# Spiking neurons: a count of charge levels in place of five membrane steps

**Trace summary.** One profiled execution on the slowest core, in us unless ns is written; L12 is line 12 of the kernel. 1 busy time (PEld: TensorE's weight loads), 2 busy tenths in 40 slices (PEclk: granted clock), 3 DMA queues, 4 the chain that ended last, 5 costly groups with the idle time before them and its releaser, 6 DMA issues. The chain is left out here.

```text
span 2045.1 us, 65858 instructions
## 1 busy us (share of the span) xinstructions
PE 1890.7 (92%) x28992; PEld 1625.4 (79%) x28992; DVE 1260.8 (62%) x1514; ACT 867.8 (42%) x1078; POOL 909.0 (44%) x856
## 2 busy tenths in 40 slices
PE   6999999999999999999999999999997964699774
PEld 3988888888989888888889898888886853578664
DVE  4466584848475665748484756657474435642888
ACT  3444453545354444535453544445342313234341
POOL 0284453627272644536272726445363013434562
PEclk9999999999999999999999999999999985799887
DMA  5201120202020101201010201011013010222331
GB/s 198 79 4 32 43 72 3 72 3 71 3 72 3 71 29 45 72 3 72 3 71 3 72 3 71 28 47 72 2 64 111 4 32 2 78 73 103 113 123 53
DMA packets 42254, 106.09 MB, mean 52 GB/s; under 512 B 18944, under 2 KB 18944, under 8 KB 41984
## 3 DMA queue, kind: packets, MB, share of 16 engines
q1 hardware_dynamic: 41984, 101.79, 14.0%
HBM read 95.62 MB, written 6.16 MB: 50 GB/s over the span
## 5 line engine op out<-in xcount | busy, mean ns | idle before, releaser
L356 POOL TENSOR_TENSOR fold<-fold,prob 128x256 f32<-128x256 f32 (+1 forms) x704 | 673.1, 956 | 55.2
L76 PE MATMUL ring<-y_parts,wk_s 128*128 128x402 f32 (+1 forms) x3072 | 609.2, 351 | 3.7 <-PEq L129 3.7
L76 PE MATMUL ring<-wv_s,y_parts 128*128 128x512 f32 (+1 forms) x2496 | 598.3, 397 | 0.0
L76 PEld LDWEIGHTS ring<-y_parts,wk_s 128*128 128x128 f32 x3072 | 552.8, 189 | 19.7 <-issue 6.1
L76 PEld LDWEIGHTS ring<-wv_s,y_parts 128*128 128x128 f32 (+1 forms) x2496 | 455.0, 184 | 113.4
L350 POOL TENSOR_TENSOR fold<-prob 128x256 f32<-128x256 f32 x64 | 62.8, 982 | 753.7 <-ACT prob L393 753.7
L370 ACT ACTIVATE k_sb<-ring 128x402 f32<-128x402 f32 (+1 forms) x256 | 129.5, 506 | 376.5 <-PE ring L76 376.5
L506 DVE TENSOR_TENSOR prob<-prob,diag 128x1024 f32<-128x1024 f32 (+1 forms) x192 | 273.6, 1477 | 9.1 <-ACT diag L389 9.1
L383 ACT ACTIVATE prob<-s_ps 128x1536 f32<-128x1536 f32 (+1 forms) x128 | 199.9, 1562 | 142.9 <-PE s_ps L623 142.9
L393 ACT ACTIVATE prob<-prob 128x1024 f32<-128x1024 f32 (+1 forms) x192 | 205.7, 1121 | 1.0 <-DVE prob L506 1.0
L623 PEld LDWEIGHTS s_ps<-q_sb,k_sb 32*64 32x64 f32 x13312 | 157.2, 130 | 40.6 <-issue 39.9
(11 more groups left out here) (143 smaller groups left out, 1709.8 us busy)
## 6 DMA issues: line engine op xcount, KB each, us to landing
y_raw<-yT SPq DMA_DIRECT2D x48, 804.0 KB, 6.1
f_raw<-w_ffn SPq DMA_DIRECT2D x48, 512.0 KB, 3.3
y_raw<-yT SPq DMA_DIRECT2D x16, 792.0 KB, 9.4
p_x<-x SPq DMA_DIRECT2D x2, 1024.0 KB, 6.9
q_scratch<-p_x SPq DMA_DIRECT2D x4, 512.0 KB, 2.6
q_sb<-q_scratch SPq DMA_DIRECT2D x16, 128.0 KB, 6.9
x_sb<-x SPq DMA_DIRECT2D x4, 512.0 KB, 8.3
out<-x_sb SPq DMA_DIRECT2D x8, 256.0 KB, 3.2
```

Of the source, the lines that this page charges most:

```text
L76: mm = pe.matmul(out, left(a, c), right(b, c), start=(c == 0 and n == 0), stop=(c == DC - 1 and n == 2))
L356: pool.tensor_tensor(acc[0:m], acc[0:m], prob[0:m, i, t, :], ALU.add).then_inc(sum_step, 1)
```

**Old kernel.**

| | before |
|---|---|
| median of 3 runs | 2051.09 us (2047.29 to 2052.15) |
| the profiled execution | 2046.93 us, its span 2045.1 us |
| granted TensorE clock, mean of the span | 0.963 |
| PE, PEld, DVE, ACT, POOL busy | 1890.7, 1625.4, 1260.8, 867.8, 909.0 us |
| PE busy, 1806 to 1889 us (group 1 of tiles) | 82.39 of 83.00 us, granted clock 1.00 |
| PE busy, 1889 to 1961 us (group 2) | 54.28 of 72.00 us, clock 0.88, DVE busy 60.48, POOL 40.12 |
| PE busy, 1961 to 1985 us (group 3 begins) | 17.57 of 24.00 us, clock 0.88, DVE busy 21.18, POOL 13.64 |
| PE busy, 1985 to 2025 us (group 3 ends) | 32.06 of 40.00 us, clock 0.90, DVE busy 36.49, POOL 17.51 |
| DVE busy, 2025 to 2045 us (end) | 16.50 of 20.00 us, 28 operations |

**Task.**

```python
x = x + cross_attention(layernorm(x), ctx)
x = x + self_attention(layernorm(x))
# feed-forward, BETA 0.9, THRESHOLD 1.0, 5 steps, no norm ahead of it
h = jnp.square(jax.nn.relu(jnp.einsum('bsd,fd->bsf', x, W_fc)))      # 2048 hidden
y = jnp.einsum('bsf,df->bsd', h, W_proj)
def step(mem, _):
    reset = spike_fn(mem - THRESHOLD)            # spike_fn(u) = (u > 0)
    mem_new = BETA * mem + y - reset * THRESHOLD
    return mem_new, spike_fn(mem_new - THRESHOLD)
_, spks = jax.lax.scan(step, jnp.zeros_like(y), None, length=5)
x = x + jnp.sum(spks, axis=0) / 5
```

**Change tried.** For a constant charge the number of spikes in five steps never falls as the charge grows. `spike_levels` runs on the host and finds, by bisection, the five charges above which a first, second, ... fifth spike falls. VectorE then compares y with each level and adds up the results: five operations and one for the residual, six per tile instead of 14. A block takes at most two of them instead of three. The last two tiles are read from PSUM directly, and ScalarE's copy of them is gone; their counts lie in a free part of `context.w_raw`, no longer in the raw weights' buffer, so VectorE waits there for the last sums (`y_part`) and not for the last weight split (`w_lo`).

```diff
@@ -66,6 +66,28 @@
     if at == KEYS:
         at -= RING
     return at - 1 if at > KEYS else at
+
+
+def spike_levels(steps, beta, threshold=1.0):
+
+
+    def count(charge):
+        mem, spikes = 0.0, 0
+        for _ in range(steps):
+            mem = beta * mem + charge - threshold * (mem > threshold)
+            spikes += mem > threshold
+        return spikes
+
+    levels = []
+    for n in range(steps):
+        low, high = 0.0, 2.0 * threshold
+        while True:
+            mid = (low + high) / 2
+            if mid in (low, high):
+                break
+            low, high = (mid, high) if count(mid) <= n else (low, mid)
+        levels.append(low)
+    return levels
 
 
 def three_passes(pe, out, left, right):
@@ -1133,8 +1155,9 @@
     LAST_TILES = GROUPS[-1]
     BANKS = [(0, 1, 2, 3), (0, 1), (2, 3)]
     ALL = len(GROUPS) * FB
-    OPS = 3 * (STEPS - 1) + 2
-    PER_BLOCK = 3
+    LEVELS = spike_levels(STEPS, BETA)
+    OPS = STEPS + 1
+    PER_BLOCK = 2
     RAW, WS, AS, HS, HB = 4, 5, 2, 4, 4
     HALF = OutputAndNorm.HALF
     AHEAD = 2
@@ -1156,7 +1179,6 @@
         y_sb = context.rows.rearrange("p (t d) -> p t d", t=TT)
         acc = context.w_raw
         w_in = [sem(f"f_w_in{n}") for n in range(RAW)]
-        state = w_raw[:].rearrange("p r (h d) -> p (r h) d", d=D)
         bo_in = sem("bo_in")
         w_hi, w_lo, h_full, relu_ok, sq_ok, h_hi, h_lo = (sem("f_w_hi"), sem("f_w_lo"), sem("f_h_full"), sem("f_relu"),
                                                           sem("f_sq"), sem("f_h_hi"), sem("f_h_lo"))
@@ -1222,7 +1244,7 @@
                     act.activation(relu[:, n % AS, 0:w], h_ps[n % HB][:, 0:w], ACT.Relu).then_inc(relu_ok, 1)
                 if n >= 1:
                     high(n - 1)
-                if n % FB == AHEAD - 1 and n >= FB or n == ALL:
+                if n % FB == AHEAD - 1 and n >= FB:
                     group = n // FB - 1
                     act.wait_ge(y_part, (group + 1) * FB)
                     for t, k in zip(GROUPS[group], BANKS[group]):
@@ -1232,22 +1254,14 @@
 
         @block.vector
         def _(dve):
-            def neuron(t, k, acc):
-
-
-                y, (m0, m1, charge, total) = y_sb[:, t, :], (acc[:, n, :] for n in range(4))
-                step = (k - 1) // 3
-                old, new = (y if step == 0 else (m0, m1)[(step - 1) % 2]), (m0, m1)[step % 2]
+            def neuron(t, k, y, total):
+
                 if k == 0:
-                    return dve.tensor_scalar(total, y, 1.0, None, ALU.is_gt)
-                if k == OPS - 1:
+                    return dve.tensor_scalar(total, y, LEVELS[0], None, ALU.is_gt)
+                if k == STEPS:
                     return dve.scalar_tensor_tensor(x_sb[:, t, :], total, 1.0 / STEPS, x_sb[:, t, :],
                                                     ALU.mult, ALU.add)
-                if k % 3 == 1:
-                    return dve.scalar_tensor_tensor(charge, old, BETA, y, ALU.mult, ALU.add)
-                if k % 3 == 2:
-                    return dve.scalar_tensor_tensor(new, old, 1.0, charge, ALU.is_gt, ALU.subtract, reverse1=True)
-                return dve.scalar_tensor_tensor(total, new, 1.0, total, ALU.is_gt, ALU.add)
+                return dve.scalar_tensor_tensor(total, y, LEVELS[k], total, ALU.is_gt, ALU.add)
 
             def spikes(q):
 
@@ -1256,7 +1270,7 @@
                     dve.wait_ge(spike, q)
                 if k == 0:
                     dve.wait_ge(y_out, t + 1)
-                neuron(t, k, acc).then_inc(spike, 1)
+                neuron(t, k, y_sb[:, t, :], acc[:, 0, :]).then_inc(spike, 1)
                 if k == OPS - 1:
                     dve.wait_ge(spike, q + 1)
                     dve.sem_inc(done, 1)
@@ -1304,14 +1318,12 @@
                 spikes(q)
 
 
-            dve.wait_ge(w_lo, ALL)
+            dve.wait_ge(y_part, ALL)
             q = OPS * LAST_TILES[0]
             for k in range(OPS):
                 for j, t in enumerate(LAST_TILES):
-                    if k == 0:
-                        dve.wait_ge(y_out, t + 1)
                     dve.wait_ge(spike, q - 1)
-                    neuron(t, k, state[:, 4 * j:4 * j + 4]).then_inc(spike, 1)
+                    neuron(t, k, y_ps[BANKS[-1][j]][:], acc[:, 1 + j, :]).then_inc(spike, 1)
                     q += 1
             for j in range(len(LAST_TILES)):
                 dve.wait_ge(spike, q - 1 + j)
```

**Effect.** Run time went down by 1.5%.

| | before | after |
|---|---|---|
| median | 2050.39 us (2047.29 to 2052.15, 4 runs) | 2017.38 us (2016.07 to 2022.12, 4 runs) |
| ratio of the runs | 1 | 0.9845, 95% interval 0.9829 to 0.9861 |
| the profiled execution, its span | 2046.93, 2045.1 us | 2022.12, 2020.3 us |
| granted TensorE clock, mean of the span | 0.963 | 0.964 |
| first `project` of block 16 starts | 1889.97 us | 1892.91 us |

The kernel became 33 us faster by the medians. The two profiled executions lie only 24.8 us apart: that of before was quicker than each of its four timed runs, that of after was the slowest of its four and reached block 16 about 3 us later, in stages that the change leaves alone. So the traces are best compared by stretch. The 32 short blocks (16 to 47, of 256 tokens) lost 17.8 us and the end lost 9.9 us.

The account below looks back on a forecast made before the run. In feed-forward blocks, GpSimd's weight split, the low part and VectorE's neuron operations add up, stalling TensorE; the end lies fully on the chain. Gains 10.8 + 11.5 + 9.6 + 0.6 = 32.5 us give about 2019 us, range 2011 to 2027.

Parts of the forecast that it names:

- Neuron operations stop TensorE because they wait for GpSimd: Feed-forward, from about 1889 us: VectorE operations on SBUF do not finish while GpSimd splits a weight block; TensorE idled 3.37 us.
- The prediction's sum for an old block: Short feed-forward blocks: GpSimd's 2.4 us, the low part and three neuron operations add up instead of overlapping; 4.54 us per block.
- Blocks without neuron work go to about 2.9 us: Feed-forward: of ten blocks left without neuron operations, seven fall from 4.54 to about 2.9 us, 11.5 us less.
- Blocks with two operations lose 0.60 us each against three, 10.8 us over 18: Feed-forward, tiles 0 to 5: 18 blocks each lose one neuron operation of 0.60 us, 10.8 us less.
- The blocks together, 22.3 us: Feed-forward blocks: 10.8 us from 18 blocks losing one operation plus 11.5 us from seven blocks left with none.
- The total of 32.5 us: Whole kernel: gains of 10.8 + 11.5 us in the blocks and 9.6 + 0.6 us behind the last matmul.
- The end, 9.6 + 0.6 us: Behind the last matmul: 28 operations at 0.60 us become 12, 9.6 us less; no wait for ScalarE's first copy, about 0.6 us.
- The way to slower, TensorE's clock at its lower level all along: Both short groups: 32 blocks at 5.66 us, 181 instead of 136 us, ending near 2086 us; slower by over 0.3%: 0.01.

**Why the prediction came out right, and which of its terms was off.**

The prediction was 2019 us (2011 to 2027), against a measured 2017.38 us. The main cause of the outcome: the change takes VectorE operations out of blocks in which they and GpSimd's subtraction of a weight block keep each other from running, and halves the chain behind the last matmul. (A block is 128 hidden units; the short blocks, of 256 tokens, are 16 to 47 of the 48, and it is in these that VectorE also works on neurons.) With the new count put into the blocks alone the kernel gained 20.1 us by the ratio; with it put at the end alone, 9.8 us. Point by point:

- **Neuron operations stop TensorE because they wait for GpSimd.** Right, and shown twice. One reading was loose: the old kernel's operation of 2.49 us, said to end with GpSimd's, ended 0.54 us behind it (1910.25 against 1909.71 us), so it did nearly all its 0.68 us of work after the subtraction. The prediction's sum for an old block holds: GpSimd's 2.40, the low part of the hidden values 0.41 and three operations at 0.60 us make 4.61 us, and 4.58 us were measured. With GpSimd's subtraction cut from 1024 to 128 columns the old kernel took 2000.4 us and the changed one 1988.3 us. The short blocks took 87.9 and 86.7 us, so that the change's gain within them, 17.8 us in the traces of the whole kernels, shrank to 1.2 us. With whole subtractions but the charges of tiles 4 and 5 read from PSUM and not copied by ScalarE, the last 16 blocks fell from the changed kernel's 53.4 to 41.8 us, of which the dropped copies can account for 3.3 at most. The Trainium skill states the rule (SBUF — State Buffer, Who interferes with whom): a VectorE instruction with two SBUF inputs contends with a GpSimd instruction that reads SBUF, one with at most one SBUF input outside the 2-port modes does not, and the one that starts second blocks until the first ends. The traces agree on both sides: 2.49 us with both inputs in SBUF, 0.68 us with one in PSUM, each under a running subtraction.
- **Blocks without neuron work go to about 2.9 us.** Right: 2.82 us, TensorE's own pace, although the low part then takes 1.70 us in many of them because it waits for GpSimd. That wait fits in TensorE's slack.
- **Blocks with two operations lose 0.60 us each against three, 10.8 us over 18.** This is the term that was mis-sized. In the first short group the old kernel's blocks took 4.58 us (nine, from block 20 to 29) and the new ones 4.15 us (ten, from 17 to 27), 0.43 us less, which would be 7.7 us over 18. In the last group there was no such gain: 4.56 us before (six, from block 35 to 41) and 4.60 us after (five, from 34 to 39). So the term is worth 5 to 8 us in place of 10.8. The prediction added up GpSimd's 2.4 us, the low part and the operations as if VectorE were never idle. With fewer operations it runs dry (idle for 2.66 us at one place) while TensorE works at its lower clock after a stall (2.65 + 2.17 us for what takes 1.55 + 1.59 us at full clock). And the low part, standing behind one blocked operation, met the next subtraction and took 2.56 us in five blocks of the changed kernel, in two of the old one. With the same 36 operations put three to a block in 12 blocks, not two in 18, that happened in two blocks again, and the short blocks took 112.4 us in place of 117.5. That fits a cost for each block that holds any neuron operation, beside one for each operation. How that part divides between the lower clock and the second wait was not tried.
- **The blocks together, 22.3 us.** Somewhat high: 17.8 us in the two traces, 20.1 us (16 to 24) by the kernel with the new count in the blocks alone. The total of 32.5 us still lies close to the medians, which are 33.0 us apart; by the ratio of the runs it is 31.8 us (28.5 to 35.1), by its two parts tried alone 29.9 us, and by the blocks and the end of the two traces 27.7 us. That the forecast gain and that of the medians differ by only 0.5 us is thus partly luck. The differences between these sums are within the spread of the runs and are not assigned.
- **The end, 9.6 + 0.6 us.** Right: 19.8 us became 9.9. Of that, 9.2 us are operations (28 of them in 16.5 us became 12 in 7.3 us; the first comparison of each tile is dearer, 0.69 us from PSUM instead of 0.43) and 0.7 us is the copy that no longer stands ahead.
- **The way to slower, TensorE's clock at its lower level all along.** It went the other way: granted 0.92 and 0.94 in the two groups after 0.88 and 0.89, since fewer stalls came ahead of the slow spells.

**What to carry to other kernels.**

When VectorE and GpSimd both work on SBUF in a loop that TensorE should set, add their times up: the sum of GpSimd's operation and of VectorE's operations that keep off PSUM has to fit in TensorE's block, not each by itself. Before operations are made fewer, look whether one of their inputs can stay in PSUM; here that, with the copies to SBUF dropped, bought 11.6 us in 16 blocks, with the count of operations unchanged. And try to gather what must be in the way in few blocks: here the same 36 operations cost 5 us less in 12 blocks than in 18.

**What the runs showed of the hardware.**

- A tensor_scalar on 128x512 f32 with one input is blocked by GpSimd as well when it goes from SBUF to SBUF (1.70 to 2.12 us in the changed kernel, 0.42 us where no subtraction runs), and is not when it reads PSUM (0.68 us inside a subtraction, 0.69 us outside). The Trainium skill names tensor_scalar among the operations that can take the shared ports (SBUF — State Buffer, Who interferes with whom), and says that a PSUM operand drops f32 to the single rate (VectorE: DVE Perf Modes, Why PSUM operands drop a tier). The rows agree on both: it was held up where it read SBUF, and undisturbed it took 0.42 us from SBUF and 0.69 us from PSUM.
- The spread of the run times was smallest without the stalls, but does not simply follow them. The kernel before ranged over 8.7 us in 7 runs and that with the new end alone over 9.2 us in 4. With the short subtraction it was 1.1 and 1.3 us, in 4 runs each. The changed kernel ranged over 6.1 us in 4, one run of which makes 4.6 us; the kernel with the new count in the blocks alone, whose blocks took as long (117.6 us), ranged over 1.8 us. What shifts from run to run was not tried.
